# A two-layer video block on eight cores: every second row of x loaded channels-first, the rest transposed unscaled, with the normalisation applied to the outputs of the projections

## The chip, the cores and the metric

The kernel runs on eight cores of one Trainium2 chip. All cores run the same program; each computes four frames of one of four eight-frame videos, and no core talks to another. The metric is the device time of the slowest core in microseconds. A change counts here as one of the time when it is over about 2%.

A core has five engines with queues of their own, each worked off in order: TensorE (PE in the rows; its weight loads are PEld), VectorE (DVE), ScalarE (ACT), GpSimd (POOL) and SyncE (SP), which issues DMAs. They wait for each other through semaphores.

## The reference

x has 32 frames of 56 x 56 positions and 96 channels. Only the first part matters here:

```python
x = x + _L0_conv_ref(_ln_c(x), ...)          # _ln_c: normalise over the channels
# in _L0_conv_ref, for the normalised x:
xt = x as (position, T=8 frames, C) @ w_ft + b_ft;  ctx_t, gates_t = xt[..., :C], xt[..., C:]
#   two levels of conv over time + gelu, each times a gate; plus gelu(mean over time) times a gate; @ w_ht + b_ht -> mod_t
xs = x @ w_f + b_f;  q, ctx, gates = xs[..., :C], xs[..., C:2 * C], xs[..., 2 * C:]
#   two levels of 2-D conv + gelu, each times a gate; plus gelu(mean over the frame) times a gate; @ w_h + b_h -> mod
out = q * mod * mod_t;  return out @ w_proj + b_proj
```

Behind it come a feed-forward network in low precision, a gated 5 x 5 convolution and a second feed-forward network.

## The kernel before

A core works through stages: A (normalise and project), B (convolutions over time and over space, two channels at a time, 48 pairs), C with the first feed-forward network, G (the gated convolution) and the second feed-forward network. The order of instructions is written by hand: for each engine a function `turn(k, ...)` says which steps of which rows stand behind each other, and `turns` calls it for k = 0, 1, ...

The change lies in stage A, with its seams into B and C. Stage A has 28 rows. A row is two image lines, 112 positions, in all eight frames (96 channels each); four of the frames are the core's own. For row n:

- SyncE loads x into `a_x` (112 positions on partitions, eight frames by 96 channels).
- VectorE takes the statistics (`bn_a`, four instructions), ScalarE the square root (`sd_a`), VectorE the reciprocal (`rstd_a`), and GpSimd multiplies the row by it in place (`scale_a`). The mean needs no step, since the weights are centred once at the start (`centre_weights`).
- TensorE transposes the eight frames, four to a PSUM bank (`tr_a`). ScalarE copies the own four to `a_xT` (`xT_a`) and all eight, in blocks of 16 positions by eight frames, to `a_xB` (`xB_a`, two copies). Both have a row of ones for the bias.
- TensorE multiplies: `s_ctx`, four matmuls of 99 columns (context and three gates of the space branch); `q`, one matmul; `t_ctx`, seven matmuls of 99 columns (time branch, all eight frames, in two banks). Each fp32 matmul stands as two instructions in the trace.
- ScalarE copies q out (`q_out`) and SyncE stores it to DRAM. VectorE copies `s_ctx`'s result to `spat` (`s_out`) and `t_ctx`'s to `temp` in the tile `second` (`t_out`, two copies).

At the start and between A and B, TensorE runs matmuls that nobody reads (`keep_warm`). At the start of B, VectorE packs the gates (`pack_gates`), ScalarE stages the first channels (`stage_s`, `stage_up`, `stage_t`), and GpSimd cuts the edges of the loaded bands (`cut_w0`, `cut_w1`).

ScalarE's turn in stage A, which the change rewrites:

```python
a(sd_a, k + 2)
a(xT_a, k)
a(xB_a, k, 0)
a(xB_a, k, 1)
a(q_out, k - 1)
```

Of the kernel before, what the change touches and what calls it, by code (L numbers as in the profile page):

```python
# [18 lines left out]
ALU = mybir.AluOpType  # L19
# [7 lines left out]
C = 96  # L27
T = 8
# [12 lines left out]
WIDTHS = (0, 2 * C + 3, 2 * C + 3 + CG, 2 * C + 3 + CG + C, 2 * C + 3 + CG + 2 * C, 2 * C + 3 + CG + 3 * C)  # L41
# [27 lines left out]
def metaformer(nc, x, strips, frame_taps, weights, ffn_weights_in, constants, out):  # L69
# [14 lines left out]
    spat = place("spat", [POS, SLABS + OWN, CG], F32)  # L84
# [28 lines left out]
    d_mr = place("d_mr", [POS, SLABS], F32)  # L113
    phase_base = cursor[0]
# [67 lines left out]
    with ExitStack() as ctx:  # L182
# [8 lines left out]
        B_T1, B_S1, B_T2, B_S2, B_TM = 0, 1, 2, (3, 5), (7, 4, 6)  # L191
# [7 lines left out]
        WARM_A, WARM_B, WARM_TAIL, WARM_MEANS, WARM_ROWS, WARM_TR, WARM_G = 8, 16, 4, 6, 4, 5, 20  # L199
# [42 lines left out]
        b_cols = sem("g3_cols_zero")  # L242
# [6 lines left out]
        c_ones, c_s_ones = sem("c_ones_rows"), sem("c_s_ones_rows")  # L249
# [85 lines left out]

        BANDS_FROM = 22
# [23 lines left out]
        def _(sp):  # L360
            def load_x(n):

                if 2 * (n - XBUF) + 2 > 0:
# [1038 lines left out]
```

## Time and profile before

| | us |
|---|---|
| median of three runs | 652.66 (646.69 to 658.55) |
| the profiled execution | 645.95 |
| its span on the slowest core (core 2) | 644.2 |
| spans of all cores | 642.4 to 644.2 |
| first `s_ctx` of stage A | at 13.5 |
| last `t_out`, the end of stage A | at 121.6 |

Busy over the whole span: TensorE 90%, VectorE 82%, ScalarE 72%, GpSimd 53%. These are averages over stages with different limits, so stage A is read by itself below. The span is the time from the first to the last instruction; 1.75 us of the profiled execution's time lie around it.

### The profile page before, as it was taken

How to read it: one execution, taken by the hardware profiler on the slowest of the kernel's cores; microseconds unless marked ns; L12 is line 12 of the kernel's file. 1: busy time of each engine (PE TensorE's matmuls, PEld its weight loads, DVE VectorE, ACT ScalarE, POOL GpSimd, SP SyncE). 2: the span in 40 equal slices, each digit the busy share in tenths (PEclk: the TensorE clock that was granted, in tenths of full speed). 3: DMA queues.
4: the chain of work that ended last, by engine and by line, in shares of the span. 5: the costliest groups of instructions: out<-in, count | busy, mean ns of one | idle time of the engine just before them, and what ended most of it. 6: DMA issues, size and time to landing. Idle time of an engine off the chain costs nothing. (4 is left out here: it accounts for less than half of the span.)

```text
span 644.2 us, 14942 instructions; the slowest of 8 cores (642.4 to 644.2 us)
## 1 busy us (share of the span) xinstructions
PE 582.2 (90%) x5048; PEld 498.7 (77%) x5048; DVE 529.5 (82%) x1432; ACT 460.8 (72%) x906; POOL 344.5 (53%) x414
## 2 busy tenths in 40 slices
PE   4999999999999999999999999999769995677874
PEld 4999988888888888888878877777569995354543
DVE  4767776469999999999968999999855667999996
ACT  3665665688888888888548888888732222898896
POOL 5333343245555555555624788888886762022245
PEclk9999999999999999999999999999869998666575
DMA  8655638337756556443029422222007991021223
GB/s 221 180 155 171 189 90 213 107 94 183 183 161 165 129 163 164 129 133 95 1 75 232 112 66 74 70 75 67 12 1 188 248 248 38 2 52 46 57 52 98
DMA packets 37065, 76.32 MB, mean 118 GB/s; under 512 B 16474, under 2 KB 25114, under 8 KB 36798
## 3 DMA queue, kind: packets, MB, share of 16 engines
q1 hardware_dynamic: 36990, 75.36, 44.1%
q8 instruction: 42, 0.69, 0.5%
q14 instruction: 33, 0.27, 0.1%
HBM read 65.71 MB, written 15.23 MB: 126 GB/s over the span
## 5 line engine op out<-in xcount | busy, mean ns | idle before, releaser
L1291 POOL TENSOR_TENSOR spat<-spat,f_y 112x384 f32<-112x384 f32 (+1 forms) x58 | 54.7, 944 | 75.2 <-DVE f_y L1141 75.2
L1235 POOL TENSOR_TENSOR p1t<-g1t,tgate 64x392 f32<-64x392 f32 x48 | 48.7, 1015 | 76.5 <-DVE acct L1066 70.7
L681 PEld LDWEIGHTS ps<-w2q,f_h 128*128 128x128 fp8e5 x672 | 43.4, 117 | 51.5 <-issue 33.7
L319 POOL TENSOR_TENSOR a_x<-a_x,st_rstd 112x768 f32<-112x768 f32 x28 | 41.2, 1471 | 64.1 <-DVE st_rstd L311 63.9
L681 PE MATMUL ps<-w2q,f_h 128*128 128x96 fp8e5 x672 | 50.7, 241 | 22.5 <-ACT f_y L905 20.0
L607 PE MATMUL ps<-g1s,b_w 112*112 112x108 f32 (+1 forms) x576 | 64.4, 261 | 0.3 <-DVE spat L1055 0.3
L607 PEld LDWEIGHTS ps<-g1s,b_w 112*112 112x112 f32 x576 | 63.6, 178 | 0.6 <-issue 0.6
L891 ACT ACTIVATE f_h<-ps 128x1344 f16<-128x1344 f32 (+1 forms) x49 | 60.9, 1243 | 0.7
L607 PE MATMUL ps<-g_x,g_w 112*112 112x108 f32 (+1 forms) x576 | 57.6, 262 | 2.0 <-issue 1.3
L607 PEld LDWEIGHTS ps<-g_x,g_w 112*112 112x112 f32 x576 | 57.0, 178 | 2.6 <-issue 2.6
L672 PE MATMUL ps<-f_xT,w1q 96*128 96x448 fp8e5 (+1 forms) x174 | 55.1, 437 | 3.3 <-ACT f_h L891 2.6
L553 PEld LDWEIGHTS ps<-w_all,a_xB 97*128 97x128 f32 x392 | 48.1, 191 | 11.3 <-issue 11.3
L306 ACT ACTIVATE st_rstd<-stats,cols 112x4 f32<-112x4 f32 (+2 forms) x115 | 31.8, 296 | 30.1 <-DVE stats L297 29.9
L297 DVE BATCH_NORM_STATS2 stats<-spat 112x6 f32<-112x192 f32 x168 | 51.7, 347 | 1.7 <-POOL spat L1291 0.7
L1117 DVE TENSOR_SCALAR f_h<-f_h,b1q 128x448 f16<-128x448 f16 (+1 forms) x147 | 51.0, 400 | 0.6 <-ACT f_h L891 0.4
L1072 DVE TENSOR_TENSOR second<-acct,ps 64x196 f32<-64x196 f32 x96 | 49.4, 515 | 0.7
L943 ACT ACTIVATE ps<-ps,cols,gate_in 112x448 f32<-112x448 f32 x24 | 16.7, 698 | 45.9 <-PE ps L607 45.9
L1245 POOL TENSOR_TENSOR p2t<-g2t,tgate 64x392 f32<-64x392 f32 x48 | 48.7, 1015 | 0.0
L553 PE MATMUL ps<-w_all,a_xB 97*128 97x99 f32 x392 | 47.6, 273 | 0.0
L1024 DVE TENSOR_TENSOR b_wt<-tmix,consts 128x512 f32<-128x512 f32 x48 | 33.7, 703 | 15.1 <-PE ps L599 14.7
L824 ACT ACTIVATE b_tx<-second 128x392 f32<-128x392 f32 x48 | 44.5, 928 | 0.0
L319 POOL TENSOR_TENSOR f_x<-f_xn,st_rstd 112x384 fp8e5<-112x384 f32 (+1 forms) x29 | 33.6, 1158 | 17.8 <-DVE st_rstd L311 17.7
(122 smaller groups left out, 1634.3 us busy)
## 6 DMA issues: line engine op xcount, KB each, us to landing
b_w<-strip_copies SPq DMA_DIRECT2D x24, 593.2 KB, 6.2
g_w<-strip_copies SPq DMA_DIRECT2D x24, 593.2 KB, 6.8
b_w<-strip_copies SPq DMA_DIRECT2D x24, 397.2 KB, 6.3
a_x<-in_x SPq DMA_DIRECT2D x28, 336.0 KB, 3.5
q_scratch<-a_q SPq DMA_DIRECT2D x28, 168.0 KB, 2.9
c_q<-q_scratch SPq DMA_DIRECT2D x28, 168.0 KB, 2.4
c_x<-in_x SPq DMA_DIRECT2D x28, 168.0 KB, 2.3
y<-spat SPq DMA_DIRECT2D x27, 168.0 KB, 2.7
```

Source lines behind the costliest of these rows:

```text
L297: op = nc.vector.bn_stats(stats[:, s.slot + n % s.depth, i, :], src[:, 2 * i:2 * i + 2, :].rearrange("p t c -> p c t"))
L319: nc.gpsimd.tensor_tensor(dst, src, wide(st_rstd[:, s.slot + n % s.depth, 0:count], count), ALU.mult, **cast).then_inc(s.normed, 1)
L553: mm = nc.tensor.matmul(ps[:, A_T[h], CG * (b - lo):CG * (b - lo) + CG], a_xB[:, n % 2, TP * b:TP * b + TP], wft[:, :], start=True, stop=True)
L607: mm = nc.tensor.matmul(o[:, lo:hi], w[:, POS * (1 - off):POS * (2 - off)], rhs[:, lo + off * OWN:hi + off * OWN], start=(i == 0), stop=(i ...
L672: mm = nc.tensor.matmul(ps[:, f_bank(l, n) + m, 0:POS * frames(n)], w1q[l][:, 128 * m:128 * m + 128], f_xT[:, n % DEPTH, 0:POS * frames(n) ...
L681: mm = nc.tensor.matmul(ps[:, F_Y, C * j:C * j + C], f_h8[:, n % 2, HALF * m + POS * j:HALF * m + POS * j + 128], w2q[l][:, m, :], start=( ...
L891: nc.scalar.activation(h16_slot(l, n), ps[:, f_bank(l, n):f_bank(l, n) + HB, 0:POS * frames(n)], ACT.Copy).then_inc(sF[l].h16, 1)
L1072: op = nc.vector.tensor_tensor(temp[0:OWNP, :, 2 * p + g], acct[0:OWNP, p % 2, g], ps[OWNP * g:OWNP * g + OWNP, B_TM[p % 3], 0:NT], ALU.add)
L1117: op = nc.vector.tensor_scalar(h16_slot(l, n)[:, m, :], h16_slot(l, n)[:, m, :], b1q[l][:, m:m + 1], 0.0, ALU.add, ALU.max)
L1235: nc.gpsimd.tensor_tensor(p1t[0:OWNP, p % 2], g1t[0:OWNP, p % 2], both(tgate[0:OWNP, 0]), ALU.mult).then_inc(b_p1t, 1)
L1245: nc.gpsimd.tensor_tensor(p2t[0:OWNP, p % 2], g2t[0:OWNP, p % 2], both(tgate[0:OWNP, 1]), ALU.mult).then_inc(b_p2t, 1)
L1291: nc.gpsimd.tensor_tensor(x_unit(n), x_unit(n), f_y[:, n % DEPTH, 0:frames(n)], ALU.add).then_inc(sF[l].out, 1)
```

## The change

The projections are linear, so they may be fed with x that is not divided by its deviation, if the results are scaled afterwards and the bias row carries the deviation instead of ones. That is what is done.

- A new input `x_cols` holds x with channels first. Odd rows come from it by DMA (`load_xc`) into `a_xc`: 96 channels on partitions, 112 positions by eight frames, the frame innermost. Even rows are transposed by TensorE as before, but without waiting for the normalisation, and ScalarE copies the two banks into `a_xc` (`xc_a`), one number to every 32 bytes.
- ScalarE issues a small DMA (`sd_row`) that lays the square roots of the row, 112 positions by eight frames, into partition 96 of `a_xc`.
- ScalarE copies the own frames and that row from `a_xc` to `a_xT` so that they lie adjacent (`xT_a`, now reading SBUF); `t_ctx` reads `a_xc` directly. `a_xB` is gone. x is still loaded positions-first for all rows, for the statistics.
- `s_out` goes from VectorE to ScalarE: four activations, each with the reciprocal as a scale for each partition. `t_ctx` has one more column that carries the square root out; VectorE takes its reciprocal (`rstd_t`) and multiplies in `t_out`. q stays unscaled; its factor is put into the space gates and the bias row of the next product: GpSimd multiplies the gates with it at the start of B, and a hundredth row of `spat` carries it through stage C.
- `s_ctx` now has 112 moving columns and `t_ctx` 128. The columns beyond 99 and 100 are not read.
- `temp` has another order of partitions (frame innermost). So the first time convolution has its own pattern of weights (`lane_rows`, a new input; `tmix` comes in two loads instead of eight), and the gates are brought to the old order by two matmuls at the start of B.
- GpSimd's scaling of x, its rows of ones, and a memset in C go.

The core of the diff:

```diff
-WIDTHS = (0, 2 * C + 3, 2 * C + 3 + CG, 2 * C + 3 + CG + C, 2 * C + 3 + CG + 2 * C, 2 * C + 3 + CG + 3 * C)
+WIDTHS = (0, C + CG, C + 2 * CG + 1, 2 * C + 2 * CG + 1, 3 * C + 2 * CG + 1, 4 * C + 2 * CG + 1)
...
-    XBUF = 8
+    XBUF, CBUF, QBUF = 6, 4, 2
     a_x = place("a_x", [POS, XBUF, T, C], F32)
+    a_xc = place("a_xc", [C + 1, CBUF, POS, T], F32)
...
+            def load_xc(n):
+                if n % 2 == 0:
+                    return
+                if n - CBUF + 1 > 0:
+                    sp.wait_ge(a_xT_ready, n - CBUF + 1)
+                    sp.wait_ge(a_t_mm, 2 * (n - CBUF + 1))
+                sp.dma_start(a_xc[0:C, n % CBUF], x_cols[n]).then_inc(a_xc_in[n % CBUF], 16)
...
             load_x(1)
+            load_xc(1)
+
+            sp.wait_ge(a_xc_in[0], 16)
             load_x(2)
...
+            def tr_a(n, h):
+                if n % 2:
+                    return
+                pe.wait_ge(a_x_in[n % XBUF], 16 * (n // XBUF) + 16)
+                if n > 0:
+                    pe.wait_ge(a_xc_ready, n - 1 + h)
...
-                    mm = nc.tensor.matmul(ps[0:POS, A_S, CG * j:CG * j + CG], a_xT[:, n % 2, POS * j:POS * j + POS], wf[:, C:2 * C + 3], start=True, stop=True)
+                    mm = nc.tensor.matmul(ps[0:POS, A_S, POS * j:POS * j + POS], a_xT[:, n % 2, POS * j:POS * j + POS], w_all[0:C + 1, C:C + POS], start=True, stop=True)
...
-                    mm = nc.tensor.matmul(ps[:, A_T[h], CG * (b - lo):CG * (b - lo) + CG], a_xB[:, n % 2, TP * b:TP * b + TP], wft[:, :], start=True, stop=True)
+                    mm = nc.tensor.matmul(ps[:, A_T[h], TP * (b - lo):TP * (b - lo + 1)],
+                                          a_xc[:, n % CBUF, TPOS * b:TPOS * b + TPOS, :].rearrange("c j t -> c (j t)"), w_all[0:C + 1, WIDTHS[1]:WIDTHS[1] + TP], start=True, stop=True)
...
             def turn(k, a):
-                a(tr_a, k, 0)
-                a(s_ctx, k - 1)
-                a(tr_a, k, 1)
-                a(q, k - 1)
-                a(t_ctx, k - 1, 0)
-                a(t_ctx, k - 1, 1)
+                a(s_ctx, k)
+                if k >= 0:
+                    a(tr_a, k + 1, 0)
+                a(q, k)
+                a(t_ctx, k, 0)
+                if k >= 0:
+                    a(tr_a, k + 1, 1)
+                a(t_ctx, k, 1)
...
             after_A(pe)
+            nc.tensor.matmul(ps[:, B_GATES[0], 0:2 * NT], own_rows[:], temp[:, :, C:C + 2].rearrange("p k g -> p g k"), start=True, stop=True)
+            nc.tensor.matmul(ps[:, B_GATES[1], 0:NT], own_rows[:], temp[:, :, C + 2], start=True, stop=True).then_inc(b_gates_mm, 1)
...
+            def xc_a(n, h):
+                if n % 2:
+                    return
+                act.wait_ge(a_tr, n + h + 1)
...
+                nc.scalar.activation(a_xc[0:C, n % CBUF, :, OWN * h:OWN * h + OWN].rearrange("c p t -> c t p"),
+                                     ps[0:C, A_TR[h], 0:HALF].rearrange("c (t p) -> c t p", t=OWN), ACT.Copy).then_inc(a_xc_ready, 1)
+
             def xT_a(n):
-
-                act.wait_ge(a_tr, 2 * n + 1)
+                act.wait_ge(a_xc_in[n % CBUF], xc_landed(n))
+                if n % 2 == 0:
+                    act.wait_ge(a_xc_ready, n + 1)
...
-                nc.scalar.activation(a_xT[0:C, n % 2, :], ps[0:C, A_TR[0], 0:HALF], ACT.Copy).then_inc(a_xT_ready, 1)
...
+                nc.scalar.activation(a_xT[:, n % 2, :].rearrange("c (t p) -> c t p", t=OWN), a_xc[:, n % CBUF, :, 0:OWN].rearrange("c p t -> c t p"), ACT.Copy).then_inc(a_xT_ready, 1)
+
+            def sd_row(n):
...
+                act.dma_start(a_xc[C:C + 1, n % CBUF], st_rstd[:, n % nA.depth, :]).then_inc(a_xc_in[n % CBUF], 16)
...
+            def s_out(n):
+                act.wait_ge(a_s_mm, n + 1)
+                act.wait_ge(nA.rstd, n + 1)
+                for j in range(OWN):
+                    op = nc.scalar.activation(spat[:, OWN * n + j, 0:CG], ps[0:POS, A_S, POS * j:POS * j + CG], ACT.Copy, scale=spat[:, OWN * n + j, CG:CG + 1])
+                op.then_inc(a_s_out, 1)
...
             def turn(k, a):
                 a(sd_a, k + 2)
-                a(xT_a, k)
-                a(xB_a, k, 0)
-                a(xB_a, k, 1)
-                a(q_out, k - 1)
+                a(s_out, k)
+                a(sd_row, k + 2)
...
+                if k >= 0:
+                    a(xc_a, k + 1, 0)
+                a(xT_a, k + 1)
+                a(q_out, k)
+                if k >= 0:
+                    a(xc_a, k + 1, 1)
...
+            def rstd_t(n, h):
+                lo, hi = T_PART[h]
+                dve.wait_ge(a_t_mm, 2 * n + h + 1)
+                nc.vector.reciprocal(a_rt[:, n % 2, lo:hi], t_bank(h)[:, :, CG]).then_inc(a_rt_made, 1)
...
-                nc.vector.tensor_copy(temp[:, TT * n + lo:TT * n + hi, :],
-                                      ps[:, A_T[h], 0:CG * (hi - lo)].rearrange("p (b c) -> p b c", c=CG)).then_inc(a_t_out, 1)
+                dve.wait_ge(a_rt_made, 2 * n + h + 1)
+                nc.vector.tensor_tensor(temp[:, TT * n + lo:TT * n + hi, :], t_bank(h)[:, :, 0:CG],
+                                        a_rt[:, n % 2, lo:hi].unsqueeze(2).to_broadcast([TP, hi - lo, CG]), ALU.mult).then_inc(a_t_out, 1)
...
-            def scale_a(n):
-                norm_scale(pool, nA, n, a_slot(n), a_slot(n), T)
-            for n in range(R):
-                scale_a(n)
...
+            nc.gpsimd.tensor_tensor(sgate[:], slabs[:, :, C:C + 2].rearrange("p s g -> p g s"), slabs[:, :, CG].unsqueeze(1).to_broadcast([POS, 2, NS]), ALU.mult).then_inc(b_gates, 1)
+            nc.gpsimd.tensor_tensor(slabs[:, :, C + 2], slabs[:, :, C + 2], slabs[:, :, CG], ALU.mult).then_inc(b_gates, 1)
```

How it moves instructions. ScalarE in stage A, before, a turn with the rounding of one layer's FFN weights behind it (`st_rstd` is the square root, `a_q` the copy of q, `w1q` and `w2q` the weights; the line numbers are each kernel's own):

```order
L306 ACTIVATE st_rstd<-stats,cols 112x8
L781 ACTIVATE a_xT<-ps 96x448
L788 ACTIVATE a_xB<-ps 96x4x7x16 x2
L795 ACTIVATE a_q<-ps 96x448
L768 ACTIVATE w1q_59<-ps 96x384
L769 ACTIVATE w2q_61<-ps 128x288
```

And now, one turn that prepares an even row and one that prepares an odd one:

```order
L316 ACTIVATE st_rstd<-stats,cols 112x8
L851 ACTIVATE spat<-ps,spat 112x99 x4
L839 DMA a_xc<-st_rstd 1x112x8
L831 ACTIVATE a_xT<-a_xc 97x448
L845 ACTIVATE a_q<-ps 96x448
L316 ACTIVATE st_rstd<-stats,cols 112x8
L851 ACTIVATE spat<-ps,spat 112x99 x4
L839 DMA a_xc<-st_rstd 1x112x8
L821 ACTIVATE a_xc<-ps 96x4x112
L831 ACTIVATE a_xT<-a_xc 97x448
L845 ACTIVATE a_q<-ps 96x448
```

The outputs to `spat` and the DMA now stand ahead of the copies that the next `s_ctx` waits for; of the three PSUM copies a row, two remain on even rows and none on odd ones.

TensorE at the same place, before (`a_x` are the transposes, `a_xT` with 112x99 is `s_ctx`, 96x448 is `q`, `a_xB` is `t_ctx`):

```order
L528 MATMUL ps<-consts,a_x 96x112 x4
L544 MATMUL ps<-w_all,a_xT 112x99 x4
L528 MATMUL ps<-consts,a_x 96x112 x4
L535 MATMUL ps<-a_xT,w_all 96x448
L553 MATMUL ps<-w_all,a_xB 128x99 x7
```

Now:

```order
L574 MATMUL ps<-w_all,a_xT 112x112 x4
L540 MATMUL ps<-consts,a_x 96x112 x4
L566 MATMUL ps<-a_xT,w_all 96x448
L584 MATMUL ps<-w_all,a_xc 128x128 x4
L540 MATMUL ps<-consts,a_x 96x112 x4
L584 MATMUL ps<-w_all,a_xc 128x128 x3
L574 MATMUL ps<-w_all,a_xT 112x112 x4
L566 MATMUL ps<-a_xT,w_all 96x448
L584 MATMUL ps<-w_all,a_xc 128x128 x7
```

`s_ctx` stands first in the turn, the transposes for the next row stand behind it, and every second turn has none.

TensorE between the warming matmuls of stage A and the first convolutions of B, now:

```order
L531 MATMUL ps<-consts 128x128 x16
L603 MATMUL ps<-second,consts 128x392
L604 MATMUL ps<-second,consts 128x196
L626 MATMUL ps<-b_su,b_w_75 112x112
L627 MATMUL ps<-b_su,b_w_75 112x112
L626 MATMUL ps<-b_su,b_w_75 112x112
```

The two rows that read `second` are new there; before, the rows that read `b_w` followed the warming ones.

## Rows read from the trace of the kernel before

**Rows 1.** Busy us by stretch: PE, PEld, DVE, ACT, POOL; granted clock, DMA share, GB/s.

```profile
12.00:16.00 4.00, 3.21 (x27) 2.61 (x26) 2.40 (x8) 3.48 (x9) 3.18 (x3) 1.00 1.04 259
...
26.00:110.00 84.00, 84.00 (x703) 75.15 (x702) 60.01 (x179) 52.25 (x113) 32.62 (x24) 1.00 0.56 155
```

**Rows 2.** Timeline, TensorE, 109 to 125 us: start us, us, engine, line, count.

```profile
110.57 0.94 PE L544 MATMUL ps<-w_all,a_xT 97*112 97x99 f32 x8
...
112.49 1.70 PE L553 MATMUL ps<-w_all,a_xB 97*128 97x99 f32 x14
...
114.41 0.94 PE L544 MATMUL ps<-w_all,a_xT 97*112 97x99 f32 x8
...
117.86 0.95 PE L544 MATMUL ps<-w_all,a_xT 97*112 97x99 f32 x8
...
120.93 3.76 PE L505 MATMUL ps<-consts 128*128 128x128 f32 x32
...
124.53 0.36 PE L590 MATMUL ps<-b_su,b_w 112*112 112x112 f32 x2
```

**Rows 3.** Timeline, ScalarE in the same stretch, idle before and releaser in brackets.

```profile
110.77 0.54 ACT L781 ACTIVATE a_xT<-ps 96x448 f32<-96x448 f32 x1 [1.38 <-PE ps L528]
...
111.21 0.53 ACT L788 ACTIVATE a_xB<-ps 96x448 f32<-96x448 f32 x1
```

**Rows 4.** Groups by line and form: count, busy us, mean ns, idle before.

```profile
L824 ACT ACTIVATE b_tx<-second 128x392 f32<-128x392 f32 x48 | 44.5, 928 | 0.0
...
L1055 DVE TENSOR_TENSOR spat<-p1s,ps 112x224 f32<-112x224 f32 x48 | 27.4, 571 | 1.6
...
L814 ACT ACTIVATE b_su<-spat 112x224 f32<-112x224 f32 x48 | 29.6, 616 | 0.4 <-POOL b_su L1224 0.4
...
L1050 DVE TENSOR_TENSOR ps<-ps,sgate 112x224 f32<-112x224 f32 x48 | 18.3, 381 | 0.1
...
L832 ACT ACTIVATE g1s<-ps 112x224 f32<-112x224 f32 x48 | 16.8, 349 | 1.5 <-PE ps L591 1.5
...
L781 ACT ACTIVATE a_xT<-ps 96x448 f32<-96x448 f32 x28 | 15.1, 539 | 27.9 <-PE ps L528 27.9
...
L306 ACT ACTIVATE st_rstd<-stats,cols 112x8 f32<-112x8 f32 x28 | 8.5, 305 | 10.1 <-DVE stats L297 10.1
...
L764 ACT ACTIVATE table_warm<-cols 112x1 f32<-112x1 f32 x1 | 0.2, 203 | 0.0
```

**Rows 5.** Timeline, SyncE's issues, from 16 us.

```profile
16.15 0.31 SPq L369 DMA_DIRECT2D q_scratch<-a_q  x1
...
20.34 1.47 SPq L448 DMA_DIRECT2D gate_in<-in_f  x1
```

**Rows 6.** DMA issues up to 125 us: size, median us to landing.

```profile
b_w<-strip_copies SPq DMA_DIRECT2D x3, 593.2 KB, 8.7
...
gate_in<-in_f SPq DMA_DIRECT2D x1, 1.0 KB, 3.5
```

**Rows 7.** Timeline, VectorE and the first s_ctx on TensorE.

```profile
8.47 0.59 DVE L975 COPY w_all<-ps 96x195 f32<-96x195 f32 x2 [2.32 <-PE ps L499]
...
8.98 1.14 DVE L297 BATCH_NORM_STATS2 stats<-a_x 112x6 f32<-112x192 f32 x4
...
10.49 0.20 DVE L311 RECIPROCAL st_rstd<-st_rstd 112x8 f32<-112x8 f32 x1 [0.37 <-ACT st_rstd L306]
...
13.47 0.94 PE L544 MATMUL ps<-w_all,a_xT 97*112 97x99 f32 x8
```

**Rows 8.** Timeline, end of stage A on VectorE, start of B on ScalarE.

```profile
120.47 1.14 DVE L990 COPY second<-ps 128x396 f32<-128x396 f32 x2 [1.05 <-PE ps L553]
...
122.06 0.62 ACT L814 ACTIVATE b_su<-spat 112x224 f32<-112x224 f32 x1 [0.41 <-POOL b_su L1224]
...
122.58 0.92 ACT L824 ACTIVATE b_tx<-second 128x392 f32<-128x392 f32 x1
```

**Rows 9.** Groups by line and form, one GpSimd product.

```profile
L1235 POOL TENSOR_TENSOR p1t<-g1t,tgate 64x392 f32<-64x392 f32 x48 | 48.7, 1015 | 76.5 <-DVE acct L1066 70.7 <-ACT g1t L840 5.8
```

More of the change, by code:

```diff
@@ L278, in after_A, with q_all_stored @@
             eng.wait_ge(s_bq, 4)
+        def q_all_stored(eng):
+            for u in range(QBUF):
+                eng.wait_ge(a_q_stored[u], 16 * len(range(u, R, QBUF)))
         def after_B(eng):
+            eng.wait_ge(b_gates, 4)
             eng.wait_ge(b_outs, PAIRS)
@@ L467, in _ @@
                 load_bands(q)
-            for u in range(2):
-                sp.wait_ge(a_q_stored[u], 16 * (R // 2))
+            q_all_stored(sp)
             for n in range(2):
@@ L494, in _, with keep_warm @@
         def _(pe):
+            pe.wait_ge(s_const_in, 16)
+            def keep_warm(bank, count):
+                for _ in range(count):
+                    nc.tensor.matmul(ps[:, bank, 0:TP], ident[:], ident[:], start=True, stop=True)
+            def tr_a(n, h):
[5 more added lines that the diff above has]
+                for j in range(OWN):
+                    mm = nc.tensor.transpose(ps[0:C, A_TR[h], POS * j:POS * j + POS], a_slot(n)[:, OWN * h + j, :], ident[0:POS, 0:POS])
+                mm.then_inc(a_tr, 1)
+            tr_a(0, 0)
+            tr_a(0, 1)
+            keep_warm(A_T[0], WARM_A)
             pe.wait_ge(s_load_a, 16)
@@ L499, in _ @@
                 nc.tensor.matmul(ps[0:C, A_W[i], 0:w.shape[1]], p_centre[:], w[0:C, :], start=True, stop=True).then_inc(s_cw, 1)
-            pe.wait_ge(s_const_in, 16)
-            def keep_warm(bank, count):
-                for _ in range(count):
-                    nc.tensor.matmul(ps[:, bank, 0:TP], ident[:], ident[:], start=True, stop=True)
             keep_warm(A_T[0], WARM_A)
@@ L623, in tm @@
                 pe.wait_ge(b_g2t, p + 1)
+                pe.wait_ge(b_gates, 4)
                 if p - 2 > 0:
@@ L1207, in _ @@
             nc.gpsimd.memset(eps_t[:], EPS_T).then_inc(s_const, 1)
-            pool.wait_ge(s_const, 3)
-            for u in range(2):
-                for rows in (a_xT[C:C + 1, u], a_xB[C:C + 1, u]):
-                    nc.gpsimd.memset(rows, 1.0).then_inc(a_ones, 1)
-            pool.wait_ge(a_ones, 4)
-            def scale_a(n):
-                norm_scale(pool, nA, n, a_slot(n), a_slot(n), T)
-            for n in range(R):
-                scale_a(n)
             nc.gpsimd.memset(g3_cols[:], 0.0).then_inc(b_cols, 1)
@@ L1350 @@
         edges[W * r + W - 2:W * r + W, 2:4] = 0.0
+    own_rows = np.zeros((TPOS, T, 2, OWN, TPOS), np.float32)
+    for j in range(TPOS):
+        for t in range(OWN):
+            own_rows[j, t, :, t, j] = 1.0
+    own_rows = own_rows.reshape(TP, TP)
     def below(w, b, gap=0):
```

182 lines of the change are left out of this document (96 added, 86 removed).

## The prediction

> **What bounds the kernel now.** I read the busy time by stretch first. Between 26 and 110 us, in the stage that the change rewrites (stage A), TensorE is busy 84.00 of 84.00 us at a granted clock of 1.00; ScalarE has 52.25, VectorE 60.01 and GpSimd 32.62 [rows 1]. Then the timeline of the last rows, taking the start of the four matmuls of `s_ctx` as the mark of a turn. Rows 25 and 26 start at 110.57 and 114.41: 3.84 us for a turn with eight transposes. Row 27 starts at 117.86 and the warming matmuls behind it at 120.93: 3.07 us for a turn without them, so eight transposes are worth 0.77 us [rows 2]. ScalarE waits in that time: it idles 1.38 us ahead of each `a_xT`, until the transposes are there [rows 3]. So stage A goes at TensorE's pace, and ScalarE fits into its shadow. The reader should keep one thing: the order on ScalarE has cost nothing until now, because its 1.38 us of waiting absorbed it.
>
> Stage A ends when the last `t_out` is done, at 120.47 + 1.14 = 121.61 us [rows 8]. The stages behind are almost untouched.
>
> **What is removed.** Fourteen rows lose their transposes, 14 x 0.77 = 10.8 us of TensorE; the wider moving operands of `s_ctx` (112 for 99) and `t_ctx` (128 for 99) cost nothing, as 128-column weights with 128 columns moving take 3.76 / 32 = 0.118 us each in the warming row and with 99 moving 1.70 / 14 = 0.121 [rows 2]. If TensorE stayed the bound, a pair of rows would take 3.84 + 3.07 = 6.91 us for 7.68. GpSimd's scaling goes; it was not waited for in a full turn. VectorE gives `s_out` away and takes two small reciprocals, and its 60.01 of 84 us stay about the same, so it doesn't decide.
>
> **What ScalarE gets.** This is the part that decides. Per row it loses its three PSUM copies of 0.54 us (`a_xT` and both `a_xB`) and gets four scaled outputs, one DMA issue, an `a_xT` that reads SBUF, and on even rows two copies into `a_xc`.
> - Scaled output, 99 columns from PSUM with a per-partition scale: the nearest row with such an operand is the square root, 0.305 us for 8 columns, against 0.203 for one column without it [rows 4]. Columns cost (0.539 - 0.349) / 224 = 0.85 ns each [rows 4], so 0.305 + 91 x 0.85 ns = 0.382 us. Queued instructions start about 0.1 us before the one ahead ends (122.06 with 0.62 long, the next at 122.58) [rows 8], so four take 4 x 0.282 = 1.13 us of the engine.
> - The new `a_xT` reads frames that lie 32 bytes apart. No row has that stride; the nearest are `b_tx` and `b_su`, which read every 396 bytes: 0.928 us for 392 columns and 0.616 for 224, where 224 from PSUM take 0.349 [rows 4]. That is 1.86 ns a column; 448 columns make 0.616 + 224 x 1.86 ns = 1.03 us. Lower bound 0.54, the present copy.
> - The copies into `a_xc` write at 32 bytes. No ScalarE row writes with a stride. VectorE's do: 0.571 us with a write every 396 bytes, against 0.381 into PSUM [rows 4], 0.85 ns more for each of 224 columns. By that 448 columns take 0.54 + 0.38 = 0.92, by the reading price 1.03. Bounds 0.54 to 1.03; I take 1.03, since VectorE's strided total, about 1.9 ns a column, equals ScalarE's strided read.
>
> The Trainium skill ("SBUF — State Buffer", the note on cachelines in the section "Door 1: The DMA port swizzle") says that an access that goes to a new 16-byte line pays a penalty, four fp32 elements being free. By that rule a stride of 32 bytes pays on the read and on the write, which is the forecast; without it the sum would be the second rival below. The rows at 396 bytes agree, and none here shows 32.
>
> - The DMA issue on ScalarE's queue (`sd_row`, 112 pieces of 32 bytes). ScalarE issues none in this trace. SyncE's store of `a_q` takes 0.31 us, its load of two numbers to a partition 1.47 [rows 5]: these are the bounds above, and nothing is the bound below, if the queue issues while the four outputs (1.13 us) still run. I take nothing: it stands right behind those four, and 0.31 fits into them.
>
> **The new loop.** `s_ctx` of a row needs `a_xT` of that row, and ScalarE makes it behind the outputs of the row before. From one `s_ctx` to the next, if the next row is even: its matmuls until the result is read 0.98 (0.94 and 0.04 to the reader), four outputs 1.13, first copy into `a_xc` 1.03 + 0.04, `a_xT` 1.03 + 0.04, weight load 0.10: 4.35 us. Then ScalarE still has `q_out`, the second copy and the square root, 0.44 + 0.93 + 0.21, ahead of the next outputs, which begin 1.34 us after the matmuls instead of 0.98. So to an odd row: 1.34 + 1.13 + 1.07 + 0.10 = 3.64. A pair takes 7.99 us, 0.31 more than now, though TensorE has 6.91 of work in it: TensorE would wait a microsecond in each pair for ScalarE.
>
> **The sum.** First `s_ctx`: the chain from the centred weights (VectorE, 8.47 + 0.59 = 9.06 [rows 7]) goes over one reciprocal (0.20), the statistics of row 1 (1.14) [rows 7] and its root 0.31, since these stand ahead of `a_xT` of row 0 (1.07) and the load (0.14): 11.9, against 13.47 [rows 7]. Fourteen turns of 3.64 and thirteen of 4.35 make 107.5. The two pieces of FFN weights on ScalarE, 384 and 288 columns each, by the price of the PSUM copies make 1.4: row 27 starts at 120.8, and the present tail (121.61 - 117.86 = 3.75), with 0.2 for a reciprocal, ends stage A at 124.75. That is 3.1 us later than 121.61.
>
> Stage B begins with two more matmuls (the gates of the time branch), 2 x (392 + 196) columns or 9.2 of the warming matmuls' 128, at 0.118 us some 1.1 us. They stand behind the warming ones, which now end as the first `s1` starts (120.93 + 3.76 against 124.53 [rows 2]), so they count in full. GpSimd gets two products of gates ahead of its edge cuts, 224 + 112 columns at 1.015 us for 392 [rows 9], 0.9 us; the first cut is not wanted before these matmuls are through, so they are hidden. At the other end of stage B and in C nothing in a row changes its shape by more than one partition.
>
> So 645.95 (profiled execution) + 3.1 + 1.1 = 650.2. The median shown is 652.66, 6.7 above that execution; on its level the forecast is **657**. A measurement of this kernel can tell about 2% (13 us) from no change.
>
> **Rivals.**
> 1. The issue on ScalarE's queue is not hidden. It is in every turn of the loop, 27 times: 0.31 adds 8.4 (665), 1.47 adds 39.7 (697). This is the slower side; it decides from 0.33 us a row upward, where 27 x 0.33 with the 4.2 above pass 2%. For it: small pieces made SyncE's issue long. Against: `sd_row` moves 32 bytes a piece, not 8, and four activations cover it.
> 2. Writing with a stride is free on ScalarE (0.54). Then the even turn falls to 0.98 + 1.13 + 0.58 + 1.07 + 0.10 = 3.86, the odd one to 0.98 + 1.13 + 1.07 + 0.10 = 3.28: 96.1 for 107.5, 11.4 less, 645. For it: `a_xB` writes in a permuted order in 0.53 now [rows 3], though in runs of 16. Against: VectorE's rows.
> 3. The read is free too: TensorE stays the bound, 14 x 3.07 + 13 x 3.84 = 92.9, 14.6 less, and the start gains 0.5: 642. Against: `b_tx` and `b_su`.
> 4. The row of roots lands late. Loop over two rows: 0.14 + 0.98 + 1.13 + landing + 1.07 must stay under 7.99, so it hurts from a landing of 4.7 us. The small `gate_in` landed in 3.5; only a 593 KB band took 8.7 [rows 6]. A landing of 6 would give 9.32 a pair, 18 us more: 675.
> 5. TensorE's clock falls, as it now waits. Against: busy 3.21 of 4 us it kept 1.00 [rows 1], and 6.91 of 7.99 is more.
>
> **How the numbers follow.** Forecast 0.38; the issue partly shown (0.3 to 0.45) 0.13; above 1 us 0.07; free writes 0.20; both free 0.14; late landing 0.05; clock 0.03. The range from 641 to 668 leaves out the long issue, the late landing and the clock, 0.15. Faster by over 2% (under 640) is half of "both free" and a quarter of "free writes", 0.12, from errors in the start; slower (over 666) is half of the partly shown issue, the long one, the landing and the clock, 0.21; the rest, 0.67, is within 2%.
>
> **What would show it.** In stage A of the changed profile: `a_xT` at 1.03 us and not 0.54; the copies into `a_xc` at 0.92 to 1.03; the outputs at 0.38; TensorE idle about 1 us a pair, its `s_ctx` released by ScalarE's `a_xT`; turns alternating between 4.35 and 3.64; the last `t_out` near 125. The prediction is wrong if TensorE is still busy throughout, if ScalarE idles ahead of the copies, or if the issue stands as a gap between outputs and copies.

## The result, and the profile after

The changed kernel is slower: 666.54 us (median of 4 runs, 664.59 to 667.78) against 649.67 us of the kernel before beside it, ratio 1.029, interval 1.026 to 1.032. The ratio compares fast executions alone, and the median before has a slow one in it: by the ratio the change costs some 19 us (0.029 x 649.67). The prediction had no change to be told (657 us on 652.66).

The slowest core's span went from 644.2 to 664.2 us, and the whole increase lies in stage A and just behind it. By stretch (busy us of PE, PEld, DVE, ACT and POOL, granted clock, DMA share, GB/s), the second line answering to [rows 1]:

```profile
16.00:26.00 10.00, 6.29 (x27) 5.13 (x26) 2.53 (x9) 3.76 (x9) 0.00 (x0) 0.67 0.71 183
26.00:110.00 84.00, 78.70 (x576) 67.79 (x576) 47.37 (x189) 68.35 (x164) 0.00 (x0) 0.95 0.68 188
116.00:126.00 10.00, 6.43 (x48) 5.25 (x46) 3.95 (x16) 5.61 (x14) 0.00 (x0) 1.00 1.01 266
126.00:140.00 14.00, 13.36 (x94) 11.69 (x95) 4.98 (x15) 11.02 (x25) 0.34 (x3) 0.88 0.46 131
```

TensorE idles now (78.70 of 84 us), and its granted clock falls to the lower of its two levels in stretches that hold long waits (the mean is 0.67 from 16 to 26 us; it was 0.50 from 22 to 28 us, behind a wait of ScalarE that ended at 20.85). ScalarE has gone from 52.25 to 68.35 us of 84, so neither engine is full: both wait for something else. What ScalarE waited for in stage A (total us, times, longest):

```profile
ACT a_xT L831 <- DMA a_xc<-st_rstd: 15.1, 7, 5.5
ACT spat L851 <- PE ps L574: 12.1, 15, 2.1
```

`a_xc<-st_rstd` is the row of roots, issued by `sd_row` on ScalarE's own queue. The other cores show 10.7 to 16.5 us of the same wait, in 7 to 11 pieces. Two of them on ScalarE's timeline, each behind the issue of the same row's roots (ahead of the first, row 2's roots were issued too):

```profile
11.55 0.53 ACTq L839 DMA_DIRECT2D a_xc<-st_rstd  x1
...
14.35 0.52 ACTq L839 DMA_DIRECT2D a_xc<-st_rstd  x1
...
20.85 1.00 ACT L831 ACTIVATE a_xT<-a_xc 97x448 f32<-97x448 f32 x1 [5.49 <-DMA a_xc<-st_rstd]
...
116.11 0.52 ACTq L839 DMA_DIRECT2D a_xc<-st_rstd  x1
...
125.59 1.00 ACT L831 ACTIVATE a_xT<-a_xc 97x448 f32<-97x448 f32 x1 [4.28 <-DMA a_xc<-st_rstd]
```

Row 1's roots were issued at 11.55 and let `a_xT` start at 20.85 us, 9.3 us later; row 25's took 9.5. Both landings lie where loads fill the DMA engines: their busy share was 0.97 to 1.03 from 12 to 22 us, and 1.01 from 116 to 126 us. The median of all is 4.6 us, for 3.5 KB (DMA issues, size and median us to landing, beside the loads they share the engines with; compare [rows 6]):

```profile
a_x<-in_x SPq DMA_DIRECT2D x28, 336.0 KB, 4.5
a_xc<-in_x_cols SPq DMA_DIRECT2D x14, 336.0 KB, 4.6
...
a_xc<-st_rstd ACTq DMA_DIRECT2D x28, 3.5 KB, 4.6
```

Where no roots are waited for, the loop is faster than before. TensorE's timeline at two undisturbed turns (the transposes are L540), answering to [rows 2]:

```profile
70.19 1.04 PE L574 MATMUL ps<-w_all,a_xT 97*112 97x112 f32 x8
71.07 0.92 PE L566 MATMUL ps<-a_xT,w_all 97*96 97x448 f32 x2
71.82 1.72 PE L584 MATMUL ps<-w_all,a_xc 97*128 97x128 f32 x14
73.38 1.03 PE L574 MATMUL ps<-w_all,a_xT 97*112 97x112 f32 x8
74.25 0.55 PE L540 MATMUL ps<-consts,a_x 112*96 112x112 f32 x4
...
77.50 0.74 PE L574 MATMUL ps<-w_all,a_xT 97*112 97x112 f32 x5
```

3.19 and 4.12 us, 7.31 a pair, against 7.68 before and 7.99 forecast. ScalarE in the longer of the two, answering to [rows 3] (this turn prepares an even row; in the order of ScalarE's instructions ahead of the prediction it is the second block, not the first):

```profile
74.45 0.34 ACT L851 ACTIVATE spat<-ps,spat 112x99 f32<-112x99 f32 x1 [0.51 <-PE ps L574]
74.54 0.53 ACTq L839 DMA_DIRECT2D a_xc<-st_rstd  x1
74.69 0.81 ACT L851 ACTIVATE spat<-ps,spat 112x99 f32<-112x99 f32 x3
75.37 0.98 ACT L821 ACTIVATE a_xc<-ps 96x448 f32<-96x448 f32 x1
76.44 1.02 ACT L831 ACTIVATE a_xT<-a_xc 97x448 f32<-97x448 f32 x1
77.36 0.52 ACT L845 ACTIVATE a_q<-ps 96x448 f32<-96x448 f32 x1
```

From 13.24 us (first `s_ctx`), 13 such pairs and one turn of 3.19 would start the last `s_ctx` at 111.46 us; it started at 135.38, before at 117.86. So by this sum the loop gained 6.4 us and 23.9 were lost: 15.1 in ScalarE's waits for roots, the rest in rows at the lower clock behind the waits (from 21.91 to 28.98 us a turn took 7.07 us for 4.12), in the start, and in two turns with FFN weights, which the sum leaves out (0.59 us more each before). The end of stage A, from VectorE's last output to stage B's first matmul (before: 121.61 to 124.53 us [rows 2, 8]):

```profile
138.91 0.47 DVE L1055 TENSOR_TENSOR second<-ps,a_rt 128x297 f32<-128x297 f32 x1
```

```profile
138.47 3.74 PE L531 MATMUL ps<-consts 128*128 128x128 f32 x32
142.05 1.59 PE L603 MATMUL ps<-second,consts 128*128 128x392 f32 x2
143.46 0.90 PE L604 MATMUL ps<-second,consts 128*128 128x196 f32 x2
144.18 0.38 PE L626 MATMUL ps<-b_su,b_w 112*112 112x112 f32 x2
```

That is 4.80 us in place of 2.92: the two gates matmuls stand behind the 16 warming ones, 2.13 us. From that matmul to the end of the span it is 520.0 us (519.7 before): the time behind the seam did not change.

### The profile page after: what moved, and what is told of

Read it like the earlier page. It is cut to its first block and busy times, and to the rows that moved or that the text cites. A ratio compares the mean times of both kernels' runs of the same rounds, so it can differ in the third digit from the quotient of the medians.

```text
span 664.2 us, 14839 instructions; the slowest of 8 cores (657.1 to 664.2 us)
## 1 busy us (share of the span) xinstructions
PE 590.5 (89%) x4940; PEld 499.6 (75%) x4940; DVE 518.3 (78%) x1459; ACT 490.3 (74%) x990; POOL 300.0 (45%) x383
## 5 line engine op out<-in xcount | busy, mean ns | idle before, releaser
L718 PEld LDWEIGHTS ps<-w2q,f_h 128*128 128x128 fp8e5 x672 | 42.8, 116 | 51.6 <-issue 33.6
L584 PEld LDWEIGHTS ps<-w_all,a_xc 97*128 97x128 f32 x392 | 54.4, 209 | 13.3 <-issue 9.6
L584 PE MATMUL ps<-w_all,a_xc 97*128 97x128 f32 x392 | 55.5, 291 | 0.1
L1185 DVE TENSOR_SCALAR f_h<-f_h,b1q 128x448 f16<-128x448 f16 (+1 forms) x147 | 52.5, 411 | 0.4 <-ACT f_h L955 0.3
L316 ACT ACTIVATE st_rstd<-stats,cols 112x4 f32<-112x4 f32 (+2 forms) x115 | 31.5, 293 | 28.5 <-DVE stats L307 28.4
L1093 DVE TENSOR_TENSOR b_wt<-tmix,lane_rows 128x512 f32<-128x512 f32 x48 | 34.0, 710 | 15.2 <-PE ps L635 15.0
L574 PE MATMUL ps<-w_all,a_xT 97*112 97x112 f32 x224 | 29.5, 277 | 14.9 <-ACT a_xT L831 14.9
```

Source lines behind the costliest of these rows:

```text
L584: mm = nc.tensor.matmul(ps[:, A_T[h], TP * (b - lo):TP * (b - lo + 1)], a_xc[:, n % CBUF, TPOS * b:TPOS * b + TPOS, :].rearrange("c j t -> ...
L718: mm = nc.tensor.matmul(ps[:, F_Y, C * j:C * j + C], f_h8[:, n % 2, HALF * m + POS * j:HALF * m + POS * j + 128], w2q[l][:, m, :], start=( ...
L1185: op = nc.vector.tensor_scalar(h16_slot(l, n)[:, m, :], h16_slot(l, n)[:, m, :], b1q[l][:, m:m + 1], 0.0, ALU.add, ALU.max)
```

## The experiments

The theory: the unscaled rows make a row of 3.5 KB of roots a link in ScalarE's chain, and its landing, not any engine's work, sets stage A. Rivals: the added loads as such (bytes), the start, the seam and the stores of `q`. Ratios are to the kernel before on the same chip.

**1. No wait for the landing.** The roots go to a partition that nobody reads:

```
-act.dma_start(a_xc[C:C + 1, n % CBUF], st_rstd...).then_inc(a_xc_in[n % CBUF], 16)
+act.dma_start(a_xcs[C + 1:C + 2, n % CBUF], st_rstd...).then_inc(a_side_in[n % CBUF], 16)
```

> The changed kernel, with the small DMA of the roots sent to a partition that nobody reads; row 96 of a_xc stays at one, so the bias is not multiplied by the deviation (part of the computation left out). Everything else stands where it stood, the DMA issue too. Theory (late landing of the roots, 15.1 us of waits in stage A, with TensorE's clock falling behind them): no such wait is left, the undisturbed pair of turns stays at 7.31 us, stage A ends near 117 us for 139.4, the ratio to the kernel before is 0.99 to 1.00. Rival (TensorE's clock falls because ScalarE's order makes it wait, landings or not): the clock still dips under 0.9 in stage A and the ratio stays at 1.02 or more. Rival (the loop on ScalarE is longer than before, as forecast): 7.9 us a pair, ratio about 1.006.

652.95 us, 1.0085 (1.0057 to 1.0113): some 70% of the loss goes with the wait, though the same DMAs run and land no sooner (median 5.9 us, second line). The undisturbed pair stayed at 7.32 us and the clock was 1.00 from 26 to 110 us, so the rivals of the clock and of a longer loop fall. The ratio is above the 0.99 to 1.00 expected. Part of what is left stands at the end of the stage, where the two buffers of `q` wait for their stores (4.1 of the 6.3 us in the last four rows):

```profile
ACT a_q L850 <- DMA q_scratch<-a_q: 6.3, 5, 2.6
...
a_xc<-st_rstd ACTq DMA_DIRECT2D x28, 3.5 KB, 5.9
```

**2. The bytes of before.** The channels-first loads are left out from row 5 on, and the later odd rows compute on old data:

```
-if n % 2 == 0:
+if n % 2 == 0 or n >= CBUF:
     return
```

> The changed kernel with the channels-first loads of rows 5, 7, 9 and so on left out (rows 1 and 3 are loaded; later odd rows compute on old data). The roots travel as before. Theory (the small DMA stands behind the big loads on the same DMA engines): its median landing falls from 4.6 to about 3 us, most waits after the first few rows go, the ratio is 1.00 to 1.01; the wait at row 1 and the one beside the band loads stay, as those loads do. Rival (112 pieces of 32 bytes are slow by themselves): the median landing stays above 4 and the ratio at 1.02 to 1.03.

660.39 us, 1.0204 (1.0168 to 1.0240). The roots land in 3.7 us at the median (second line; 150 GB/s from 26 to 110 us), and ScalarE still waits for them:

```profile
ACT a_xT L831 <- DMA a_xc<-st_rstd: 9.3, 6, 2.4
...
a_xc<-st_rstd ACTq DMA_DIRECT2D x28, 3.5 KB, 3.7
```

The added bytes lengthen the landing, and some 30% of the loss goes with them; the other 70% is paid without them. So neither expectation held whole: the landing fell as the theory had it, and the ratio stayed where the rival had it.

**3. Another order of the first loads.** The FFN weights are loaded in the first two turns, row 2 waits for no roots, and rows 3 and later wait for row 1's and not for row 0's:

```
-sp.wait_ge(a_xc_in[0], 16)
 load_x(2)
+sp.wait_ge(a_xc_in[1], 32)
```

> The changed kernel with the start's loads reordered: x of row 2 goes ahead of the wait, rows 3, 4, 5 and the channels-first row 3 wait until the roots of row 1 have landed, and the FFN weights go behind, into the first two turns. Theory: the wait of 5.5 us at row 1 goes, about 5 us less, ratio about 1.02. Rival (the start is bound by the bytes of x, not by the roots): the second s_ctx stays near 21 us and the ratio at 1.03.

666.73 us, 1.0339 (1.0275 to 1.0403): nothing gained. The second `s_ctx` came at 18.50 in place of 21.91 us, and the wait moved to the fourth row (3.73 us) and to later ones (13.3 us in all, in seven pieces). The order of the start is no remedy while each row waits for its roots.

**4. The roots one row earlier.** Statistics, square root and `sd_row` stand one turn ahead, so that a landing has a turn more before it is waited for:

```
-a(sd_a, k + 2)
+a(sd_a, k + 3)
 a(s_out, k)
-a(sd_row, k + 2)
+a(sd_row, k + 3)
```

> The changed kernel with statistics, root and the small DMA one row earlier on VectorE and ScalarE, so that the roots have two turns of about 3.7 us instead of one to land. Theory: waits on the landing in stage A fall from 15.1 us to under 5 (only the start and the band loads can exceed 7 us), ratio 1.00 to 1.01. Rival (the clock, or the order on ScalarE): ratio stays at 1.02 or more, since no work is removed.

655.92 us, 1.0147 (1.0104 to 1.0190): half of the loss goes, less than expected. The landing is no shorter (5.4 us), but no core waits over 0.6 us in all for it, and TensorE is nearly full from 26 to 110 us at its full clock:

```profile
26.00:110.00 84.00, 83.59 (x646) 72.17 (x646) 52.58 (x210) 77.41 (x184) 0.00 (x0) 1.00 0.74 200
```

Experiment 1 takes the wait away and this one gives the landing more time while computing the whole result; the waits go in both. So the late landing is the cause of the waits, and between 26 and 110 us the clock had followed them. What it still loses: the first `s_ctx` comes at 17.0 us, since ScalarE stands behind row 2's statistics; at the end ScalarE waits for `q`'s stores; and the seam is as long as it was.

**5. A start laid out for that.** Row 2 is loaded ahead of SyncE's wait for the first roots, the FFN weights in the first two turns, and in these turns ScalarE takes the next statistics behind `a_xT`:

```
+late = k in (-1, 0)
+if not late:
     a(sd_a, k + 3)
 ...
+if late:
+    a(sd_a, k + 3)
+    a(sd_row, k + 3)
```

> The roots one row earlier, as in the run before, and the start laid out for it: row 2 is loaded ahead of the wait for the first roots, the FFN weights in the first two turns, and in the first two turns ScalarE takes the next row's statistics behind the unscaled copy, not ahead of it. With the roots early, the first s_ctx came at 17.0 us and the fourth at 30.7 us, against 13.24 and 32.08 us in the changed kernel. Theory (the loss at the start is order: ScalarE stood behind the landing of row 2 with row 0's copy behind it): the first s_ctx at about 13 us, the fourth at about 27 us, 3 to 4 us gained on the 655.9 us of the run before: about 652.5 us, ratio to the kernel before 1.008. Rival (the start is bound by the bytes of rows loaded in both layouts): the first s_ctx may come early, but the fourth stays near 30 us, and the time at about 656 us, ratio 1.0145.

654.11 us, 1.0091 (1.0061 to 1.0122). The first `s_ctx` came at 13.51 and the fourth at 26.84 us, as the theory had it. Waits for `q`'s stores, 6.0 us on the profiled core and 3.0 the longest, took part of that back.

**6. The end as well.** A third buffer for `q`, and 5 warming matmuls ahead of the gates in place of 16:

```
-XBUF, CBUF, QBUF = 6, 4, 2
+XBUF, CBUF, QBUF = 6, 4, 3
-WARM_A, WARM_B, ... = 4, 16, ...
+WARM_A, WARM_B, ... = 4, 5, ...
```

> The same with the end of stage A mended: a third buffer for q's rows (in memory that stage A doesn't use) and 5 keep-warm matmuls in place of 16 ahead of the two gates matmuls. With the roots early, the last two q copies waited 0.63 and 1.17 us for stores, and stage B's first matmul came 2.1 us behind the end of 16 warm matmuls. Theory: the q waits go and the gates matmuls lie where the warm ones lay, so 3.5 to 4 us less than the kernel with the new start alone: about 648.5 us, ratio 1.002 (from 0.995 to 1.006). Rival (ScalarE's table load and its staging of stage B's first operands set the seam, 2.4 us from the end of the last output to the first staged operand's end): only the q waits go, 1.8 us: about 651 us.

648.36 us against 648.33, 1.0000 (0.9975 to 1.0025): the whole loss is gone. The seam, on VectorE and TensorE:

```profile
121.92 0.47 DVE L1062 TENSOR_TENSOR second<-ps,a_rt 128x297 f32<-128x297 f32 x1
```

```profile
121.48 1.28 PE L532 MATMUL ps<-consts 128*128 128x128 f32 x10
122.60 1.65 PE L604 MATMUL ps<-second,consts 128*128 128x392 f32 x2
124.07 0.90 PE L605 MATMUL ps<-second,consts 128*128 128x196 f32 x2
124.92 0.42 PE L627 MATMUL ps<-b_su,b_w 112*112 112x112 f32 x2
```

2.53 us from the last output to the first matmul, for 4.80 after the change and 2.92 before: the gates now lie where warming matmuls lay, while ScalarE stages its first operands anyway. So the rival that ScalarE sets the seam holds only for what is below 2.5 us.

**7. The end alone.** The same two lines in the changed kernel, the roots as late as they were.

> The changed kernel with the end alone mended (third q buffer, 5 warm matmuls instead of 16), the roots as late as they were. Theory: the gates matmuls cost the seam 2.1 us (142.05 to 144.18 us), and most of that goes; q's stores were hardly waited for, because the roots' waits spread the rows: about 664 us, ratio 1.026. Rival (the end is as costly as the roots): 6 us or more, 660 us, 1.02.

665.63 us, 1.0264 (1.0221 to 1.0307). The same edit that is worth 0.9% behind experiment 5 is worth 0.3% here, inside the intervals: the stores of `q` are a wait only when the rows come fast.

**8. No wait for the landing, with the same end.** Experiment 1 with the two lines.

> The kernel without the roots' landing (the roots go to a row that nobody reads, so the bias is not scaled by the root) with the same end. It stood at 652.95 us (1.0085), with q waits of 6.3 us in all, the longest 2.65 us, and the gates matmuls at the seam. Theory: 2 to 3 us of q waits and 2 us of the seam go: about 648.5 us, ratio 1.002, and this is what early roots can reach at best. Rival (the store waits are the band loads' contention, and come back as late x loads or at the next buffer): 2 us at most, 651 us.

646.28 us, 0.9966 (0.9936 to 0.9995). With no landing to wait for (and the bias not scaled) this order stands 0.3% below the kernel before. Experiment 6 stands 0.3% above it, so roots that are a row early, with that start, hide nearly all of the landing.

**9. Stage B's band loads two turns later** (`BANDS_FROM` 22 to 24), on experiment 6, whose last row waited 1.47 us for its roots beside these loads.

> The kernel with roots early, the start and the end mended, and stage B's first band loads (3 x 990 KB) two turns later, in turns 24 to 26 in place of 22 to 24. In that kernel the last rows' roots landed beside these loads, and their rows waited 1.47 us for roots and 0.41 us for a q store. Theory (the last landings are late because of the band loads): these waits go, stage B starts 1.5 us earlier, about 646.8 us, ratio 0.9975 to the kernel before. Rival (the band loads are then late for stage B's first pairs): stage B waits for bands, some 5 us lost, 652 us, 1.007.

647.74 us, 1.0002 (0.9986 to 1.0019). The last pairs run undisturbed, and stage B takes no longer behind its first matmul (125.83 to 645.4 us), but nothing is gained on the whole: on the profiled core the start was slower (fifth `s_ctx` at 33.81 us, 31.09 in experiment 6; 30.87 to 31.39 on the other cores).

**10. Rows 1 and 3 transposed too**, on experiment 9, which takes 672 KB out of the start:

```
+FIRST = 4
+by_dma = lambda n: n % 2 == 1 and n >= FIRST
 ...
-if n % 2 == 0:
+if not by_dma(n):
     return
```

> The kernel with the later bands, and rows 1 and 3 transposed as well, so that channels on rows come by DMA from row 5 on (rows 5, 7, ... 27). It takes 672 KB out of the first 20 us, in which the DMA engines were busy 0.99 of the time, and the roots of rows 1 to 3 land beside less. Theory (the start is bound by its bytes and its landings): the fifth s_ctx at 29 to 30 us in place of 31.09 us, 1 to 2 us gained: about 645.5 us, ratio 0.9955. Rival (the turns of rows 1 and 3 at 4.12 us in place of 3.19 us take it back): no change, 647 us.

648.97 us, 1.0029 (1.0011 to 1.0047): no gain; the fifth `s_ctx` came at 34.27 us. Bytes alone do not bind the start. Another part of it is TensorE's clock, which stood at the lower level from 14 to 18 us, behind idle time ahead of the first `s_ctx` (before: 1.00 from 12 to 16 us [rows 1]):

```profile
14.00:18.00 4.00, 3.64 (x14) 3.00 (x15) 1.22 (x5) 2.27 (x7) 0.00 (x0) 0.50 1.02 272
```

**11. Every row transposed.** Experiment 10 with no channels-first load at all (`FIRST = R`).

> The same with every row transposed: the channels-first loads are undone and the rest of the change stays (unscaled copies, ScalarE's adjacent frames, scaled outputs, roots early). It tells what the loads are worth once the roots are early. Theory (TensorE's chain sets the turns): every turn 4.12 us, as a transposed row's turn was in the changed kernel, in place of a mean of 3.66: 23 x 0.47, some 11 us less the gain of fewer bytes: about 656 us, ratio 1.012. Rival (ScalarE becomes the bound, as the prediction's loop had it: its instructions are some 4.9 us a row without overlap, 4.35 us as reckoned): turns of 4.35 us or more, 660 us or more, 1.02. A third: the loads bought nothing, turns of 3.7 us, 646 us.

662.67 us, 1.0245 (1.0223 to 1.0266). Turns take 4.26 us, between TensorE's 4.12 and the rival's 4.35, and ScalarE is the full engine:

```profile
26.00:110.00 84.00, 80.38 (x631) 69.30 (x629) 46.31 (x186) 82.34 (x178) 0.00 (x0) 1.00 0.49 141
...
a_xc<-st_rstd ACTq DMA_DIRECT2D x28, 3.5 KB, 2.2
```

The rival of ScalarE as the bound held, by the time and the full engine. The loads are worth 2.2% once the roots are early (0.0216 x 647.55 = 14.0 us between experiments 10 and 11). The second line (DMA issues) is the landing at 141 GB/s: 2.2 us, against 4.6 at 188 GB/s in the changed kernel and 5.7 at 207 in experiment 6:

```profile
26.00:110.00 84.00, 82.86 (x640) 71.43 (x639) 51.83 (x207) 76.45 (x182) 0.00 (x0) 1.00 0.79 207
...
a_xc<-st_rstd ACTq DMA_DIRECT2D x28, 3.5 KB, 5.7
```

**12 and 13. The start once more**, on experiment 9: 16 warming matmuls ahead of the first `s_ctx`, rows 4 and 5 loaded when row 2's roots are there, the FFN weights later, row 0's copies ahead of row 1's statistics; then, in 13, VectorE's statistics of rows 4 and 5 behind its output of row 1:

```
-if k == 1:
+if k == 2:
     bn_a(4)
-    bn_a(5)
     rstd_a(4)
+    bn_a(5)
 ...
```

> The kernel with later bands and the start laid out once more. In that kernel TensorE idled 4.36 us ahead of the first s_ctx and its granted clock was 0.50 from 16 to 18 us (the kernel before: 1.00), and the third row's roots took 9.2 us to land beside the loads of rows 3 to 5 and the FFN weights. Here: 16 warm matmuls ahead of the first s_ctx in place of 4; row 0's unscaled copies ahead of row 1's statistics on ScalarE; rows 4 and 5 loaded only when row 2's roots have landed; the FFN weights loaded in turns 3 and 4 and transposed in turns 6 and 9; the statistics of rows 4 and 5 behind the first scaled outputs. Theory (the start's loss is the clock behind that idle time and the landings): the fifth s_ctx at about 29 us in place of 33.8 us (31.1 us in the kernel with bands as they were), 2 to 4 us gained: about 645 us, ratio 0.996 to the kernel before. Rival (the start is bound by its bytes, later loads only move the wait to rows 5 to 8): no change, 647.7 us, 1.000.

> The kernel with the start laid out once more, and one new wait of that layout taken out. There the first three s_ctx came at 12.40, 15.59 and 19.84 us, but the fourth at 28.21 us: the third row's position contexts waited 3.54 us for VectorE's output of row 1, which stood in VectorE's queue behind the statistics of rows 4 and 5 and so behind their loads (landed at 20.39 us and later). Here these statistics stand behind that output. Theory (what is left of the loss is such waits of the start, not the change's loop): the fourth s_ctx at 23 to 24 us, the fifth at 28 to 29 us in place of 33.98 us, some 4 us gained on 649.6 us: about 645 us, ratio 0.996 to the kernel before. Rival (bytes and landings bind the start, the wait moves to rows 3 to 6): the fifth s_ctx stays above 31 us, the time at 648 us or more, ratio 1.000.

649.58 us, 1.0021 (1.0001 to 1.0041), and 648.72 us, 1.0011 (0.9993 to 1.0029). In 12 the first rows came fast (12.40, 15.59, 19.84 us) and then stood; in 13 the wait taken out was followed by the next, behind ScalarE (TensorE's timeline of each):

```profile
25.18 3.24 PE L586 MATMUL ps<-w_all,a_xc 97*128 97x128 f32 x14 [3.54 <-DVE second L1063]
```

```profile
25.21 3.35 PE L586 MATMUL ps<-w_all,a_xc 97*128 97x128 f32 x14 [2.76 <-ACT a_xc L823]
```

In 13 the fourth `s_ctx` came at 25.6 to 28.4 us, by core, the fifth at 30.2 to 33.6. By the time the rival held: the wait moves, the time stays. No version that computes the whole result beats the kernel before; experiments 6, 9 and 13 equal it.

## Why the prediction was wrong

- **The step that failed: "The row of roots lands late", a rival with a chance of 0.05 and nothing in the sum.** Its threshold, a landing of 4.7 us, was fit: in the undisturbed turns the `a_xT` at 76.44 us reads roots that were issued at 71.52, 4.92 us before. (Two of its terms were off and cancel: a pair takes 7.31 us and not 7.99, and the issue runs beside the four outputs, not behind them.) What failed is the landing itself. It was taken from one load of 1 KB, 3.5 us [rows 6], as a fixed price. That load was issued at 20.34 us in the kernel before, where the DMA engines moved 273 GB/s up to 22 us and 46 up to 24, some 160 on the mean; the change itself adds traffic (188 GB/s in the loop for 155). Measured, the landing is a spread: median 4.6, up to 9.5 us, in one kernel, and over the kernels the median went from 2.2 us with the least traffic to 6.1 in experiment 5. With the median at the threshold, landings in the tail become waits: 7 of 28, 15.1 us on the profiled core. That the wait is the cause is shown by experiments 1 and 4, in which the same DMAs run and the wait is taken away or given more time.

- **The number: luck in part.** 666.54 us lies within the stated 641 to 668, but that range was said to leave the late landing out. It lay high because the forecast was put on the level of the median, 6.7 us above the execution that the sum starts from. From that execution, 645.95, the sum gave 650.2, and the range would have ended at 661; the profiled execution of the changed kernel took 667.02. The rival's 18 us, for every landing at 6 us, is close to the 15.1 us measured, but these come from a few long landings.

- The Trainium skill says ("DMA: Bandwidth & Descriptors", "Issuing engines are not separate DMA queues") that DMAs started by different engines run on the same 16 DMA engines and interleave. The runs agree: a queue of its own did not shield the roots, whose landing follows the traffic of the loads (2.2 us at 141 GB/s, 4.6 at 188 in the changed kernel).

- **The loop: 7.99 forecast, 7.31 measured, and another engine sets it.** The order of ScalarE's chain was right: from `s_ctx` over outputs, copy and `a_xT` to the next `s_ctx` the longer turn takes 1.07 + 0.92 + 1.07 + 0.92 + 0.14 = 4.12 us, forecast 4.35. The four outputs were over-sized (0.92 for 1.13: one takes 0.345, and they follow each other every 0.23 us), and so was the time of the shorter turn from `s_ctx` to the first output (1.20 for 1.34). But TensorE has no idle time in either turn: the forecast gap of a microsecond a pair was not there, and one of the stated signs of being wrong, TensorE busy throughout, holds in these turns. Its own work is 7.31 us a pair and not 6.91. The wider operands, put at nothing, cost 0.12 us a row (3.19 for 3.07; `s_ctx` 0.88 for 0.79 from start to start), and the eight transposes 0.93 where 0.77 was read: 0.76 for themselves and 0.17 for `t_ctx`, which they split (1.73 for 1.56).

- **The prices of strided access were right**: `a_xT` 1.023 us for 1.03, the copies 0.979 for 1.03, answering to [rows 4] (line, count, busy us, mean ns, idle before):

```profile
L851 ACT ACTIVATE spat<-ps,spat 112x99 f32<-112x99 f32 x80 | 20.8, 345 | 8.6 <-PE ps L574 8.4
L831 ACT ACTIVATE a_xT<-a_xc 97x448 f32<-97x448 f32 x20 | 20.5, 1023 | 5.9 <-DMA a_xc<-st_rstd 5.4
...
L821 ACT ACTIVATE a_xc<-ps 96x448 f32<-96x448 f32 x20 | 19.6, 979 | 1.3 <-PE ps L540 1.3
...
L845 ACT ACTIVATE a_q<-ps 96x448 f32<-96x448 f32 x20 | 10.6, 532 | 0.0
```

  The same 448 columns without a stride take 0.532 (`a_q`, from PSUM). Rivals 2 and 3 (free strides) fall. This agrees with the rule that the prediction cites from the Trainium skill ("SBUF — State Buffer", "Door 1: The DMA port swizzle"). The sum's chain on ScalarE had right prices for the copies and too little overlap of the outputs.

- **The issue on ScalarE's queue is hidden**, as taken: 0.52 us, and the outputs run beside it (74.45, 74.54 and 74.69 us above). From the first output to the next copy it is 0.92 us with an issue, and 0.92 without one (133.26 to 134.18 us). Rival 1 falls.

- **The clock** was given 0.03. From 26 us on it fell behind the waits and was 1.00 from 26 to 110 us again in experiments 1, 4, 6 and 8: there it is a consequence, which enlarges each wait. In the start it is not: in experiment 8, which waits for no roots, it was 0.50 from 12 to 18 us, and the first turn took 5.78 us for 3.19.

- **The seam** was mis-sized, 2.13 us for 1.1: by column count the gates were priced at the warming matmuls' 0.118 us for 128 columns, but they took 1.41 and 0.72 us from start to start, twice that per column. Why is not shown; they read `second` at a stride, and no run changes that.

- **The start** was forecast earlier (first `s_ctx` at 11.9 us) and came at 13.24; the second row stood 5.49 us for roots. With no wait for roots, losses beside the loop take back most of its gain: in experiment 8 the pairs would put the last `s_ctx` at 111.59 us from its first at 13.37, and it came at 118.43. Of these 6.8 us, 2.6 lie in the first turn, 2.3 in the last one beside the band loads (gone with later bands, experiment 9), and the rest mostly in the turns around the FFN weights, which cost the kernel before too. Which of clock, landings and order holds the start is not settled: experiments 10, 12 and 13 moved the wait and kept the time.

## What to carry to other kernels

When a change puts a small transfer into a chain that was engine to engine before, price its landing as a spread under the traffic of that stage after the change, not as one number from one other load, and ask how many turns of slack the longest has; one row of slack took away the waits here. Count what a change adds to the bound engine with what it removes: TensorE lost transposes worth 0.77 us a pair by the rows, and its pair fell by 0.37, from 7.68 to 7.31. Matmuls that are put at a seam belong in the place of warming ones there, not behind them.

## What the runs showed of the hardware

- A transfer of 3.5 KB within SBUF, in pieces of 32 bytes, landed in 2.2 us at the median with 141 GB/s on the DMA engines (26 to 110 us), in 3.7 with 150, in 4.6 with 188 and in 5.7 with 207; at least two in the changed kernel took over 9 us.
- A DMA issue of 0.52 us on ScalarE's queue ran while ScalarE's activations went on: the next output started 0.15 us after it.
- ScalarE's scaled outputs of 99 columns take 0.345 us each but follow each other every 0.23 us (0.92 / 4).
